# One embedding field of 15 sample tiles fetched row by row from SP's queue, with addresses from registers

## The diff under test

The last field in slot order (field 31, a table of 1250 rows) leaves GpSimd's gathers in tiles 0 to 14: 26 fields remain there, and a tile's eight units keep their number. SP fetches that field with one DMA for each sample, 128 for each tile, each of one table row of 256 floats (1 KB) from HBM into one partition of `single_rows`. The row's address comes from a register: the ids lie in SBUF in `single_ids`, and SP reads 16 of them at a time into registers. Two buffers take turns, and a buffer is free when c7 of the tile two before has been transposed. TensorE transposes the fetched field as the last of unit c7, behind a wait for all 128 transfers. The last tile is as before.

```diff
+SINGLE = 1
+AT_A_TIME = 16
...
+def singles(t, n_tiles):
+    return 0 if t == n_tiles - 1 else SINGLE
...
-    n = n_fields - h
+    n = n_fields - h - singles(t, n_tiles)
...
+    single = of_tile[:, :, len(fields) - SINGLE:].transpose(2, 0, 1).reshape(-1, P)
+    return np.ascontiguousarray(np.concatenate([gathered, looked_up, single]), dtype=np.int32)
...
+        single_rows = [sb(f"single_rows{u}", [P, SINGLE, D]) for u in range(2)]
+        single_ids = sb("single_ids", [TILES, SINGLE, P], I32)
...
+        ids_single = ids[n_rows + TILES * HOT:, :].rearrange("(f t) s -> t f s", f=SINGLE)
...
+            def fetch_singles(t):
+                if t > 1:
+                    sp.wait_ge(ring_ready, DC * (use_no[t - 2, "c", UNITS - 1] + 1))
+                for f in range(SINGLE):
+                    first, count = sum(table_rows[:fields[N - SINGLE + f]]), table_rows[fields[N - SINGLE + f]]
+                    of_field = table[first:first + count, :]
+                    for p in range(0, P, AT_A_TIME):
+                        _, row_of = nc.values_load_multi_w_load_instructions(
+                            single_ids[t:t + 1, f, p:p + AT_A_TIME], engines=[mybir.EngineType.SP], min_val=0, max_val=count - 1,
+                            skip_runtime_bounds_check_because="an id is a row of its table")
+                        for a in range(AT_A_TIME):
+                            sp.dma_start(single_rows[t % 2][p + a:p + a + 1, f, :], of_field[bass.ds(row_of[a], 1), :]
+                                         ).then_inc(singles_landed[t % 2], 16)
...
+            sp.dma_start(single_ids[:], ids_single).then_inc(single_ids_landed, 16)
             load_hot_ids(1)
...
+            sp.wait_ge(single_ids_landed, 16)
             for t in range(TILES):
+                if singles(t, TILES):
+                    fetch_singles(t)
                 if t + 2 < TILES:
 
                     sp.wait_ge(one_hot_made, max(made_by(t, h) for h in range(hots(t, TILES))))
...
             def turn(t, k):
                 use, slots, n = use_no[t, "c", k], units_of[t][k], cold_no[t, k]
                 pe.wait_ge(rows_landed[n % ROWS], landed_count(n))
+                come = [rows[n % ROWS][:, a, :] for a in range(len(slots))]
+                if k == UNITS - 1 and singles(t, TILES):
+                    pe.wait_ge(singles_landed[t % 2], 16 * P * SINGLE * (t // 2 + 1))
+                    come += [single_rows[t % 2][:, f, :] for f in range(SINGLE)]
                 for c in range(DC):
                     ring_free(use, c)
-                    for a in range(len(slots)):
-                        last = pe.transpose(ring_ps[use % RING][:, c, a, :], rows[n % ROWS][:, a, c * P:(c + 1) * P], ident[:])
+                    for a, field in enumerate(come):
+                        last = pe.transpose(ring_ps[use % RING][:, c, a, :], field[:, c * P:(c + 1) * P], ident[:])
                     last.then_inc(ring_ready, 1)
...
+                if k == UNITS - 1:
+                    slots = range(slots[0], N)
```

More of the change, by code:

```diff
@@ L118, in lay_out_ids @@
     looked_up = of_tile[:, :, :HOT].transpose(0, 2, 1).reshape(-1, P)
-    return np.ascontiguousarray(np.concatenate([gathered, looked_up]), dtype=np.int32)
+    single = of_tile[:, :, len(fields) - SINGLE:].transpose(2, 0, 1).reshape(-1, P)
+    return np.ascontiguousarray(np.concatenate([gathered, looked_up, single]), dtype=np.int32)
 def first_rows(_, table_rows, fields):
@@ L158, in dlrm_tower @@
     cold_no = {unit: n for n, unit in enumerate(cold)}
-    assert all(max(map(len, of_tile)) <= FG and of_tile[-1][-1] == N - 1 for of_tile in units_of)
+    assert all(max(map(len, of_tile)) <= FG and of_tile[-1][-1] == N - 1 - singles(t, TILES) for t, of_tile in enumerate(units_of))
     assert sorted(uses) == sorted([(t, "c", k) for t, k in cold]
@@ L242, in dlrm_tower @@
         rows_landed = [sem(f"rows_landed{r}") for r in range(ROWS)]
+        single_ids_landed = sem("single_ids_landed")
+        singles_landed = [sem(f"singles_landed{u}") for u in range(2)]
         ring_ready = sem("ring_ready")
@@ L287, in dlrm_tower @@
         ids_cold = ids[0:n_rows, :].rearrange("(p a) b -> p (a b)", p=P).rearrange("p (t f) -> p t f", f=N)
-        ids_hot = ids[n_rows:, :].rearrange("(t h) s -> t (h s)", h=HOT)
+        ids_hot = ids[n_rows:n_rows + TILES * HOT, :].rearrange("(t h) s -> t (h s)", h=HOT)
+        ids_single = ids[n_rows + TILES * HOT:, :].rearrange("(f t) s -> t f s", f=SINGLE)
         @block.sync
```

## What the kernel has to compute

```python
e = jnp.stack([tbl_0[ids[:, 0]], tbl_1[ids[:, 1]], ..., tbl_31[ids[:, 31]]], axis=1)   # (2048, 32, 256)
dots = jnp.einsum('bnd,bmd->bnm', e, e)
z = dots[:, iu, ju]                       # the 496 pairs i < j
h = jnp.concatenate([z, dense_ctx], axis=1)          # (2048, 512)
h = jnp.maximum(h @ W_top1 + b_top1, 0.0)            # 512 -> 512
h = jnp.maximum(h @ W_top2 + b_top2, 0.0)            # 512 -> 256
y = h @ W_top3                                       # (2048, 1)
```

## Where the time went without the edit

| | |
|---|---|
| median of 3 runs | 590.68 us |
| the profiled execution's own time | 590.6 us |
| its span | 588.5 us |
| mean granted TensorE clock | 0.994 of full speed |
| TensorE (PE) busy | 534.4 us (91%) |
| GpSimd (POOL) busy | 423.2 us (72%) |
| VectorE (DVE) busy | 293.4 us (50%) |
| ScalarE (ACT) busy | 161.2 us (27%) |
| chain that ended last | PE 66%, POOL 15%, DMA 9%, issue 6%, DVE 4% |

### Profiler output for the unedited kernel

The page is one execution under the profiler, slowest core; times in us unless marked ns, Lnnn a source line. Parts: engine busy times, 40 slices in busy tenths (PEclk is TensorE's granted clock), DMA queues, the critical chain, the costliest instruction groups (busy, mean ns, idle before and its releaser), DMA issues.

```text
span 588.5 us, 29291 instructions
## 1 busy us (share of the span) xinstructions
PE 534.4 (91%) x13555; PEld 495.3 (84%) x13555; DVE 293.4 (50%) x945; ACT 161.2 (27%) x324; POOL 423.2 (72%) x440
## 2 busy tenths in 40 slices
PE   0356999999999999999999999998999999999996
PEld 0346888999999998999899898988989998899885
DVE  3768564463636545463745446364454635451222
ACT  3364123232222222222222222221222222221221
POOL 6878777777777777777777777777777777777700
PEclk9998999999999999999999999999999999999998
DMA  8994434343343434343343434344343433333300
GB/s 208 271 280 134 132 105 128 109 125 112 106 130 109 132 105 130 111 128 106 110 126 109 130 104 132 106 112 127 107 128 111 130 106 109 108 105 110 109 5 3
DMA packets 29742, 71.29 MB, mean 121 GB/s; under 512 B 10049, under 2 KB 10449, under 8 KB 29621
## 3 DMA queue, kind: packets, MB, share of 16 engines
q0 software_dynamic: 20784, 56.78, 34.2%
q1 hardware_dynamic: 8837, 12.64, 7.5%
HBM read 69.38 MB, written 0.01 MB: 118 GB/s over the span
## 4 chain that ended last, share of the span: by engine, by line
PE 66%; POOL 15%; DMA 9%; issue 6%; DVE 4%; ACT 1%; SPq 0%; POOLq 0%
PE ring_ps L378 24%; POOL rows L347 15%; PE dots_ps L398 14%; PE ring_ps L365 14%; DMA rows<-in_table,ids_all 8%; PE feat_ps L419 8%; PE hid_ps L431 3%; DVE one_hot L508 1%; DVE turned L515 1%; PE feat_ps L410 1%; DVE squares L529 1%; DVE parts L518 1%; PE ring_ps L449 0%; PE dots_ps L449 0%; DVE turned L499 0%
## 5 line engine op out<-in xcount | busy, mean ns | idle before, releaser
L347 POOL DMA_INDIRECT rows<-in_table,ids_all x433 | 422.4, 975 | 133.8 <-issue 120.4
L378 PE MATMUL ring_ps<-one_hot,parts 125*128 125x128 bf16 x3792 | 227.7, 221 | 6.7 <-DVE turned L499 6.7
L378 PEld LDWEIGHTS ring_ps<-one_hot,parts 125*128 125x128 bf16 x3792 | 221.0, 99 | 8.5 <-issue 7.6
L499 DVE COPY turned<-ring_ps 128x128 f32<-128x128 f32 (+2 forms) x207 | 108.7, 531 | 188.6 <-PE ring_ps L365 105.2
L499 ACT COPY turned<-ring_ps 128x128 f32<-128x128 f32 (+2 forms) x207 | 107.6, 522 | 336.3 <-PE ring_ps L365 184.2
L365 PE MATMUL ring_ps<-ident,rows 128*128 128x128 f32 x866 | 125.0, 286 | 39.1 <-DMA rows<-in_table,ids_all 38.5
L508 DVE TENSOR_SCALAR one_hot<-hot_ids,row_no 125x128 bf16<-125x128 int32 (+1 forms) x600 | 128.1, 299 | 61.5 <-PE ring_ps L378 61.5
L365 PEld LDWEIGHTS ring_ps<-ident,rows 128*128 128x128 f32 x866 | 95.7, 144 | 47.9 <-DMA rows<-in_table,ids_all 27.9
L398 PEld LDWEIGHTS dots_ps<-turned 128*32 128x32 f32 x8192 | 91.4, 110 | 25.9 <-issue 11.7
L398 PE MATMUL dots_ps<-turned 128*32 128x32 f32 x8192 | 110.5, 200 | 2.5 <-ACT turned L499 1.2
L419 PE MATMUL feat_ps<-feats,w_sb 128*128 128x128 f32 x480 | 60.5, 279 | 0.0
(11 more groups left out here) (34 smaller groups left out, 64.6 us busy)
## 6 DMA issues: line engine op xcount, KB each, us to landing
rows<-in_table,ids_all POOLq DMA_INDIRECT x433
hot_ids<-in_ids SPq DMA_DIRECT2D x16, 320.0 KB, 4.0
turned<-in_table SPq DMA_DIRECT2D x5, 896.0 KB
w_sb<-in_W_top SPq DMA_DIRECT2D x1, 1024.0 KB
turned<-in_table SPq DMA_DIRECT2D x5, 104.0 KB
w_sb<-in_W_top SPq DMA_DIRECT2D x1, 512.0 KB
ids_all<-in_ids SPq DMA_DIRECT2D x1, 240.0 KB, 13.3
dense_sb<-in_dense_ctx SPq DMA_DIRECT2D x1, 128.0 KB, 19.6
```

Of the source, the lines that this page charges most:

```text
L347: pool.indirect_dma_start(rows[n % ROWS][:, a, :], None, table, bass.IndirectOffsetOnAxis(ap=ids_all[:, t, f:f + 1], axis=0),).then_inc(ro ...
L378: last = pe.matmul(ring_ps[use % RING][:, c, 0, :], parts[:, x, h, v, c * P:(c + 1) * P], one_hot[:, v, h, :], start=(v == 0 and x == 0), ...
L499: copy(turned[t % 2][:, c, samples, slots[0]:slots[-1] + 1], ring_ps[use % RING][:, c, 0:len(slots) // fields_in, :].rearrange("p a (f s) ...
```

## On the chip

Run time went up by 83.4%.

The changed kernel takes 1082.95 us (median of 4 runs, 1080.86 to 1085.32) against 590.3 us before: a ratio of 1.834, 95% interval 1.826 to 1.841, so 493 us slower.

A forecast was written before the change was run, and what follows sets the result against it. The prediction took SP's queue to bound the kernel: 39 us before its fetches, 979 us for fifteen tiles at 65.3 us each, and 62 us of work behind the last c7, summing to 1080 us, range 820 to 1450.

The forecast's parts named there:

- Which engine bounds the kernel: SP's queue in tiles 0 to 14: its fetches begin at 39 us and bound the kernel at 65 us a tile.
- The price of a row: SP's queue, each one-row transfer: 0.40 us of issue and 0.11 us of register work, 0.51 us in all.
- the allowance: SP reading ids into registers and forming addresses: an estimated 0.11 us a row, which no profile row priced.
- The strongest way to the other side: SP's issue with register work under 0.27 us a row: SP stays hidden, 582 us; faster by over 1% had chance 0.11.
- The 34 us that the prediction divided: A tile's time on TensorE or GpSimd, about 34 us, leaving SP 0.27 us for each of 128 rows.
- What the freed gather is worth: One gather of 27 leaves GpSimd per tile: little more than TensorE's 8.4 us of waiting for gathered rows can return.

## Afterwards

### Why the prediction was right in the total and off in its terms

**The cause.** SP's queue sets the period of a tile, with about 0.51 us of instructions for each of 128 rows: 65.2 us from one load of hot ids to the next, against the 32.7 us that TensorE needs when nothing holds it up. Fifteen such tiles make the 493 us: 15 x 32.5 is 488. With the 128 transfers of a tile replaced by one, the kernel took 576.0 us; so the whole slowdown, and more, lies in the row-by-row fetch. Above that floor of 576 us, constant addresses in place of registers took 684 us and the full change 1083 us: 108 us are what issuing row by row adds to what stays hidden behind TensorE's work, and 399 us are the price of reading ids into registers and forming addresses.

**Which engine bounds the kernel.** The prediction said that SP would come to bound it, from about 39 us on, fifteen times over, and that 62 us of work would stand behind the last wait. The trace shows 37 us, fifteen waits of TensorE of 31.2 us on average, and 62 us. With two thirds of TensorE's look-up products left out, the time stayed at 1078 us: TensorE does not set the time, though it holds half of the chain of work that ended last.

**The price of a row.** The prediction put 0.40 us for the issue of one row and 0.11 us for its register work, 0.51 in all. The total was met by two errors that cancel, so that 1080 us came so close to 1083 is luck. The issue was taken from SP's larger single transfers (0.35 to 0.47 us each), and was too dear: with constant addresses a row took 0.30 us in all. The register work, which the prediction had no row for, was too cheap: it added 0.21 us, about twice the allowance. Its parts are one load of 1.24 us for 16 ids, 0.075 us of register instructions for each row, and the gaps between them. The Trainium skill, page "DMA: Bandwidth & Descriptors", section "Latency and other measured facts", gives about 0.6 us as the floor of a `tensor_load`. The trace agrees that it is no less: SP's loads of 16 ids into registers took 1.14 to 1.40 us.

**The strongest way to the other side.** The prediction named an issue under 0.27 us a row, register work included, as what would turn the loss into a gain. The limit is a little lower: TensorE's 32.7 us make 0.26 us a row. The 34 us that the prediction divided came, for TensorE, from a stretch of 34 us in which it was busy throughout, which says nothing of where a tile ends. The transfer instruction alone, 0.225 us, lies under the limit; even without registers, a row at 0.30 us does not. With half of the rows, SP needs 33.75 us a tile, about 1 us over TensorE's time, and the kernel took 608 us: close to the limit nearly all of the loss is gone.

**What the freed gather is worth.** The prediction allowed a gain of 8.4 us, TensorE's marked waits for gathered rows, and named 582 us as the floor. This term was too small: the kernel with one transfer for each tile came to 576.0 us, 13 us below the kernel before. The prediction read 11.2 us in which GpSimd waited for TensorE, but these are 37 gaps of 0.3 us, as long as its others: from 226 us on GpSimd's 27 gathers, 1.26 us each, set the pace of the kernel before, at 34.05 us a tile. With 26 gathers a tile took 32.7 us.

**What the small transfers themselves cost.** Nothing that could be seen: the same 1920 transfers with constant addresses came in 399 us sooner. The Trainium skill, page "Perfetto Trace Analysis", section "DMA Instruction — HWDGE (DVE, Sync)", says that the profiled time of such an instruction is the sequencer's, without the movement of the data. The trace agrees in that 0.225 us an issue, with the register work and the gaps around it, accounts for SP's pace, and the unit that needs the rows starts 1.05 to 1.21 us after the last issue of its tile has ended.

### What to carry to other kernels

An idle queue is not free capacity until its cost for one item is multiplied by the items: 128 rows at 0.51 us took 65 us from a queue that had looked empty, against a budget of 33 us. Price a transfer with an address from a register as a chain of sequencer instructions (load, arithmetic, issue, and the gap behind each), and compare its sum for one tile with the period of the busiest engine. Where another engine holds half of the chain of waits, shorten its work before you believe it: here that changed 0.4% of the time.

### What the runs showed of the hardware

- The issue of one row on SP took 0.225 us with an address from a register and register instructions in between, and 0.252 us back to back with constant addresses. Which of the two differences stretches it was not tried.
- TensorE's granted clock fell with its idle time: 0.994 of full speed before, 0.772 after, 0.697 with the look-up work cut. Behind each wait of some 30 us, the products of the unit that had waited took 0.42 us, where the kernel with one transfer for each tile shows 0.27 us. From 362.7 to 364.5 us, behind one such wait, the granted clock was 0.50, which is the lower of the two levels, 1.2 and 2.4 GHz. It cost the changed kernel next to nothing, since TensorE then waits for SP again: with the look-up products cut the clock was lower still and the time was no longer, and the work behind the last wait took 62 us, as before.
